# First loads of a two-colour feature transform: ten tiles from arrays with neighbouring rows, a 384 KB first load, weights of eight tiles in parts

**Trace summary.** The page is one execution under the profiler, slowest core; times in us unless marked ns, Lnnn a source line. Parts: engine busy times, 40 slices in busy tenths (PEclk is TensorE's granted clock), DMA queues, the critical chain, the costliest instruction groups (busy, mean ns, idle before and its releaser), DMA issues.

```text
span 165.1 us, 2093 instructions
## 1 busy us (share of the span) xinstructions
PE 159.2 (96%) x791; PEld 125.9 (76%) x791; DVE 141.2 (86%) x159; ACT 122.6 (74%) x79; POOL 2.2 (1%) x10
## 2 busy tenths in 40 slices
PE   6799999999999999999999999999999999999993
PEld 2386868888888886888888887888888888787871
DVE  0347697999995599999999999999999999977782
ACT  3148398999889999989999999969785996402110
POOL 5000000000000000000000000000000000000000
PEclk9999999999999999999999999999999999999999
DMA  4999999999999997999999663999888900000000
GB/s 131 299 408 411 410 417 416 427 408 404 427 423 419 415 419 244 387 423 421 415 425 421 272 248 83 413 324 345 359 324 326 385 2 0 2 0 4 4 1 1
DMA packets 8251, 48.12 MB, mean 291 GB/s; under 512 B 936, under 2 KB 1072, under 8 KB 3760
## 3 DMA queue, kind: packets, MB, share of 16 engines
q1 hardware_dynamic: 8152, 47.58, 72.6%
q10 hardware_dynamic: 88, 0.40, 1.0%
HBM read 47.97 MB, written 0.00 MB: 291 GB/s over the span
## 4 chain that ended last, share of the span: by engine, by line
PE 90%; DMA 5%; SPq 2%; DVE 1%; issue 0%
PE bank L676 86%; DMA raw<-x 5%; PE bank L353 2%; PE bank L690 1%; SPq L403 1%; PE bank L362 0%; PE bank L337 0%; DVE x_cast L575 0%; SPq L380 0%; SPq L389 0%; SPq L407 0%; PE bank L344 0%; PE bank L369 0%; PE bank L340 0%; PE bank L373 0%
## 5 line engine op out<-in xcount | busy, mean ns | idle before, releaser
L676 PE MATMUL bank<-x_cast,w_hi 128*128 128x512 f32 x320 | 100.7, 392 | 1.6 <-DVE x_cast L575 1.4
L676 PE MATMUL bank<-x_cast,w_lo 128*128 128x512 f32 x320 | 99.9, 389 | 0.0
L543 DVE SCALAR_TENSOR_TENSOR psq_acc<-raw,con,psq_acc 128x1024 f32<-128x1024 f32 x64 | 78.2, 1277 | 0.2 <-DMA raw<-x 0.2
L469 ACT ACTIVATE low_bits<-raw 128x4096 uint8<-128x4096 uint16 x20 | 72.3, 3616 | 2.0 <-DMA raw<-x 1.8
L676 PEld LDWEIGHTS bank<-x_cast,w_hi 128*128 128x128 f32 x320 | 59.6, 188 | 16.3 <-issue 2.0
L676 PEld LDWEIGHTS bank<-x_cast,w_lo 128*128 128x128 f32 x320 | 60.1, 188 | 12.6
L476 ACT CAST x_cast<-raw 128x2048 fp32r<-128x2048 f32 x19 | 36.3, 1910 | 9.5 <-PE bank L676 7.0
L531 DVE CAST x_cast<-raw 128x2048 fp32r<-128x2048 f32 x16 | 19.5, 1220 | 0.2 <-DMA raw<-x 0.2
L523 DVE TENSOR_TENSOR w_lo<-raw,w_hi 128x1024 fp32r<-128x1024 f32 x9 | 11.0, 1220 | 5.6 <-ACT w_hi L460 5.6
L575 DVE CAST x_cast<-raw 128x1024 fp32r<-128x1024 f32 (+1 forms) x11 | 6.9, 642 | 10.0 <-DMA raw<-slab 6.7
L460 ACT CAST w_hi<-raw 128x1024 fp32r<-128x1024 f32 x9 | 9.4, 1049 | 5.7 <-DMA raw<-w 5.7
(11 more groups left out here) (52 smaller groups left out, 30.4 us busy)
## 6 DMA issues: line engine op xcount, KB each, us to landing
raw<-x SPq DMA_DIRECT2D x35, 1024.0 KB, 7.5
raw<-x SPq DMA_DIRECT2D x9, 512.0 KB, 10.4
raw<-w SPq DMA_DIRECT2D x9, 512.0 KB, 9.5
side<-stm SPq DMA_DIRECT2D x1, 512.0 KB, 11.5
raw<-slab SPq DMA_DIRECT2D x1, 384.0 KB, 4.1
raw<-slab ACTq DMA_DIRECT2D x1, 384.0 KB, 5.9
raw<-w SPq DMA_DIRECT2D x1, 256.0 KB, 6.5
con<-consts SPq DMA_DIRECT2D x1, 249.0 KB, 9.8
```

The costliest lines, as they stand in the source:

```text
L469: nc.scalar.activation(low_bits[:, :, :], words.rearrange("p k (n h) -> p k n h", h=2)[:, :, :, 0], ACT.Copy, accum_out=low_sums[:, pair:p ...
L543: done = nc.vector.scalar_tensor_tensor(acc, x_raw[:, s % RING, kk], weight, acc, ALU.mult, ALU.add)
L676: return nc.tensor.matmul(bank[:, acc_bank(s // PER, m, b), :], (w_hi, w_lo)[part][:, tile_place(k), m * P:(m + 1) * P], x_cast[:, s % CAS ...
```

**Timings so far.**

| what | before |
|---|---|
| time, median of 3 | 167.25 us (167.03 to 167.67) |
| the profiled execution's own time | 166.88 us |
| its span | 165.1 us |
| TensorE matmuls busy | 159.2 us (96%) |
| VectorE busy | 141.2 us (86%) |
| ScalarE busy | 122.6 us (74%) |
| read from memory | 47.97 MB, mean 291 GB/s |
| TensorE's first product of the layer | starts at 7.24 us |

**Computes.**

```python
wp = wfts @ ft_w.T + ft_b          # (1024, 5120) @ (5120, 257), float32
bp = bfts @ ft_w.T + ft_b
w, wpsqt = wp[:, :256], wp[:, 256:]
b, bpsqt = bp[:, :256], bp[:, 256:]
acc = stm * concat([w, b]) + (1 - stm) * concat([b, w])
x = clip(acc, 0, 1)
x = clip(x @ l1_w.T + l1_b, 0, 1)  # 512 -> 32
x = clip(x @ l2_w.T + l2_b, 0, 1)  # 32 -> 32
x = x @ l3_w.T + l3_b              # 32 -> 1
return x + (wpsqt + bpsqt) * (stm - 0.5)
```

**Patch.** The slab becomes 384 KB over all 128 partitions in one load: the weights of tile 0 and the first 512 columns of its inputs. The other 512 columns of tile 0, the weights of tile 1 and the weights of each pair of tiles 2 to 7 come from arrays of their own, as do the inputs of tiles 1 to 9, in which the rows of one load stand next to each other in memory; before, they were cut out of the arrays of whole slots and chunks. The weights of tiles 4 to 7 (512 KB in one load, issued before tile 3) become two loads of 256 KB, issued after tile 3 and after tile 4. Tiles 0 and 1 are cast and multiplied by blocks of 512 columns. ScalarE rounds the weights of tiles 6 and 7 behind its first low-bit sum. The warm-up is 9 matmuls on a constant that the program has set, instead of 15 on a buffer that GpSimd fills.

```diff
-WARM = 15
+WARM = 9
 
 
 
 FIRST = 5
-FIRST_TILES = (slice(KC - 1, KC), slice(KC - KS, KC - 1), slice(0, KC - KS))
-FIRST_CASTS = [t + BLKS for t in range(FIRST * KS)]
+BY_BLOCKS = 2
+FIRST_CASTS = [t + 1 + min(t + 1, BY_BLOCKS) * (BLKS - 1) for t in range(FIRST * KS)]
+
+
+FIRST_CHUNKS = 2
+FIRST_TILES = (slice(KC - 1, KC), slice(KC - KS, KC - 1), slice(0, KC - KS),
+               slice(2 * KC - KS, 2 * KC), slice(KC, 2 * KC - KS))
...
+        def first_raw(part):
+            tiles = FIRST_TILES[part]
+            return w_raw[:, w_place(tiles.start // KC), tiles.start % KC:tiles.start % KC + tiles.stop - tiles.start]
...
-        def wait_tile(eng, t):
+        def wait_block(eng, t, b):
             if t == 0:
-                eng.wait_ge(slab_landed, 2 * 16)
+                eng.wait_ge((slab_landed, x_block_landed)[b], 16)
             else:
                 eng.wait_ge(x_first_landed[t - 1], 16)
+
+        def wait_tile(eng, t):
+            for b in range(BLKS if t == 0 else 1):
+                wait_block(eng, t, b)
...
-        def load_slab(eng, half):
-
-            rows = slice(half * P // 2, (half + 1) * P // 2)
-            eng.dma_start(raw[rows, W_END - KS * HALF:W_END + WIDE], slab[rows, :]).then_inc(slab_landed, 16)
...
-                if c >= W_RING:
-                    sp.wait_ge(lo_ready, c - W_RING + 1)
+                sp.wait_ge(lo_ready, c - W_RING + 1)
                 sp.dma_start(w_raw[:, w_place(c)], w[c]).then_inc(w_landed[c % W_RING], 16)
 
             def load_slot(s):
@@ -400,15 +407,22 @@
                 sp.dma_start(x_raw[:, s % RING], x[s]).then_inc(x_landed[s % RING], 16)
 
             def load_first(t):
-                sp.dma_start(x_raw[:, t // KS, t % KS], x[t // KS][:, t % KS]).then_inc(x_first_landed[t - 1], 16)
-
-            load_slab(sp, 0)
+                sp.dma_start(x_raw[:, t // KS, t % KS], x_first[t - 1]).then_inc(x_first_landed[t - 1], 16)
+
+            def load_first_weights(part):
+                dram = w_one if part == 1 else w_pairs[part - 2]
+                sp.dma_start(first_raw(part), dram).then_inc(w_first_landed[part - 1], 16)
+
+            sp.dma_start(raw[:, W_END - HALF:W_END + COLS], slab).then_inc(slab_landed, 16)
+            sp.dma_start(x_raw[:, 0, 0, COLS:WIDE], x_block).then_inc(x_block_landed, 16)
+            load_first_weights(1)
             load_first(1)
-            sp.dma_start(w_raw[:, w_place(0), 0:KC - KS], w[0][:, 0:KC - KS]).then_inc(w_first_landed, 16)
+            load_first_weights(2)
             load_first(2)
-            load_weights(1)
             load_first(3)
+            load_first_weights(3)
             load_first(4)
+            load_first_weights(4)
             load_first(5)
             sp.dma_start(con[:, :], consts).then_inc(con_landed, 16)
             load_first(6)
...
-            load_slab(act, 1)
-            act.wait_ge(slab_landed, 2 * 16)
-            for part, tiles in enumerate(FIRST_TILES):
-                if part == 2:
-                    act.wait_ge(w_first_landed, 16)
-                nc.scalar.copy(w_hi[:, tiles], w_raw[:, w_place(0), tiles]).then_inc(hi_first_ready, 1)
+            def first_hi_part(part):
+                act.wait_ge(slab_landed if part == 0 else w_first_landed[part - 1], 16)
+                nc.scalar.copy(w_hi[:, FIRST_TILES[part]], first_raw(part)).then_inc(hi_first_ready, 1)
+
+            for part in range(4):
+                first_hi_part(part)
...
+                if s == 1:
+                    first_hi_part(4)
...
-            wait_tile(dve, 0)
-            cast_first(0, slice(0, COLS))
-            cast_first(0, slice(COLS, WIDE))
-            first_lo_part(0).then_inc(lo_first_ready, 1)
-            wait_tile(dve, 1)
-            cast_first(1, slice(0, WIDE))
-            first_lo_part(1).then_inc(lo_first_ready, 1)
+            for t in range(BY_BLOCKS):
+                for b in range(BLKS):
+                    wait_block(dve, t, b)
+                    cast_first(t, slice(b * COLS, (b + 1) * COLS))
+                    if b == 0:
+                        first_lo_part(t).then_inc(lo_first_ready, 1)
             first_lo_part(2).then_inc(lo_ready, 1)
-            for t in range(KS, FIRST * KS):
-                if t == 2 * KS or t == 4 * KS:
-                    lo_part(t // KC)
+            for t in range(BY_BLOCKS, FIRST * KS):
+                if t == 2 * KS:
+                    first_lo_part(3).then_inc(lo_first_ready, 1)
+                if t == 3 * KS:
+                    first_lo_part(4).then_inc(lo_ready, 1)
+                if t == 4 * KS:
+                    lo_part(2)
                 wait_tile(dve, t)
                 cast_first(t, slice(0, WIDE))
...
-            pe.wait_ge(warm_set, 1)
+            some_w = nc.const_aps.tensor(1.0, [P, P], BF16)
+            some_x = nc.const_aps.tensor(1.0, [P, COLS], BF16)
             for _ in range(WARM):
-                some = diff[:, 0:BLOCK].bitcast(BF16)
-                nc.tensor.matmul(WARM_BANK, some[:, 0:P], some, start=True, stop=True)
-            pe.wait_ge(hi_first_ready, 1)
-            for b in range(BLKS):
-                pe.wait_ge(cast_first_ready, b + 1)
-                for m in range(MT):
-                    main_product(0, 0, m, 0, b)
-            pe.wait_ge(lo_first_ready, 1)
-            for m in range(MT):
+                nc.tensor.matmul(WARM_BANK, some_w, some_x, start=True, stop=True)
+            for t in range(BY_BLOCKS):
+                pe.wait_ge(hi_first_ready, t + 1)
                 for b in range(BLKS):
-                    main_product(0, 0, m, 1, b)
-            for t in range(1, CH_SLOTS * KS):
+                    pe.wait_ge(cast_first_ready, BLKS * t + b + 1)
+                    for part in range(2):
+                        if part == 1 and b == 0:
+                            pe.wait_ge(lo_first_ready, t + 1)
+                        for m in range(MT):
+                            last = main_product(0, t, m, part, b)
+            last.then_inc(main_done, 1)
+            for t in range(BY_BLOCKS, CH_SLOTS * KS):
                 pe.wait_ge(cast_first_ready, FIRST_CASTS[t])
-                pe.wait_ge(hi_first_ready, min(t + 1, 3))
+                pe.wait_ge(hi_first_ready, 3)
                 for part in range(2):
                     if part == 1:
-                        pe.wait_ge(*((lo_first_ready, 2) if t == 1 else (lo_ready, 1)))
+                        pe.wait_ge(lo_ready, 1)
...
-                if s < PER and s % CH_SLOTS == 0:
+                if s == CH_SLOTS:
+                    pe.wait_ge(lo_first_ready, 3)
+                elif s == CH_SLOTS + 1 or (s < PER and s % CH_SLOTS == 0):
                     pe.wait_ge(lo_ready, s // CH_SLOTS + 1)
...
-    slab = np.concatenate([w[0][:, KC - KS:].reshape(P, -1), x[0][:, 0]], axis=1)
+    w_tiles = w.transpose(0, 2, 1, 3).reshape(KT, P, HALF)
+    x_tiles = x[0:FIRST].transpose(0, 2, 1, 3).reshape(FIRST * KS, P, WIDE)
+    slab = np.concatenate([w_tiles[KC - 1], x_tiles[0][:, 0:COLS]], axis=1)
+    x_block = np.ascontiguousarray(x_tiles[0][:, COLS:WIDE])
+    x_first = np.ascontiguousarray(x_tiles[1:])
+    w_one = np.ascontiguousarray(w_tiles[KC - KS])
+    w_pairs = np.stack([np.concatenate([w_tiles[i] for i in range(tiles.start, tiles.stop)], axis=1)
+                        for tiles in FIRST_TILES[2:]])
```

More of the change, by code:

```diff
@@ L114, with build @@
 PAIRS = pairs_until(SLOTS)
-def build(nc, slab, x, w, consts, stm, out):
+def build(nc, slab, x_block, x_first, w_one, w_pairs, x, w, consts, stm, out):
     with ExitStack() as ctx:
@@ L181, in build @@
         slab_landed = sem("slab_landed")
+        x_block_landed = sem("x_block_landed")
         x_first_landed = [sem(f"x_first_landed{i}") for i in range(1, FIRST * KS)]
-        w_first_landed = sem("w_first_landed")
+        w_first_landed = [sem(f"w_first_landed{i}") for i in range(1, len(FIRST_TILES))]
         x_landed = [sem(f"x_landed{j}") for j in range(RING)]
@@ L186, in build @@
         ones_set = sem("ones_set")
-        warm_set = sem("warm_set")
         psq_w_zeroed = sem("psq_w_zeroed")
@@ L447, in _ @@
         def _(pool):
-            nc.gpsimd.memset(diff[:, 0:BLOCK].bitcast(BF16), 1.0).then_inc(warm_set, 1)
             nc.gpsimd.memset(ones[:, :], 1.0).then_inc(ones_set, 1)
@@ L458, in hi_part @@
             def hi_part(c):
-                act.wait_ge(w_landed[c % W_RING], 16 * (c // W_RING + (c % W_RING > 0)))
+                act.wait_ge(w_landed[c % W_RING], 16 * (c // W_RING))
                 nc.scalar.copy(w_hi[:, c * KC:(c + 1) * KC, :], w_raw[:, w_place(c)]).then_inc(hi_ready, 1)
@@ L496, in _ @@
                     cast_slot(s)
-                if s + 1 < PER and (s + 1) % CH_SLOTS == 0:
+                if s + 1 < PER and (s + 1) % CH_SLOTS == 0 and (s + 1) // CH_SLOTS >= FIRST_CHUNKS:
                     hi_part((s + 1) // CH_SLOTS)
@@ L521, in lo_part @@
             def lo_part(c):
-                dve.wait_ge(hi_ready, c)
```

(5 more changed lines are left out.)

**Effect.** The edit saved 0.64% of the run time.

| | before | after |
|---|---|---|
| time, median (lowest to highest) | 167.19 us (166.70 to 168.04), 8 runs | 166.23 us (165.66 to 166.99), 8 runs |
| ratio, 95% interval | | 0.9936 (0.9912 to 0.9960) |
| profiled execution, its span | 166.88 us, 165.1 us | 166.99 us, 165.2 us |
| the same, second profile of the kernel after | | 166.20 us, 164.4 us |
| first product of the layer | 7.24 us | 4.60 us |

The change makes the kernel about 1 us faster. The first profile of after caught the slowest of its eight executions, as long as the profile of before; so a second one, of 166.20 us, was taken later with the experiments and stands beside it.

A forecast was written before the change was run, and what follows sets the result against it. TensorE was taken to set the time, its gain limited by how much earlier later loads come: 1.2 us from the loads plus 0.3 us of slack at slot 6 made 1.5 us, so 165.7 us, range 164.7 to 167.2.

The forecast's parts named there:

- The first product starts at about 4.6 us, 2.6 us earlier.: Kernel start: first product needs 384 KB instead of 768 KB, there near 4.0 us, plus an estimated 0.5 us cast.
- A few tenths of new waits at tiles 1 and 2, so 2.2 us are left.: Up to tile 3: 512 KB less loaded removes the wait ending at 12.38 us; small new waits leave about 2.2 us.
- Behind that, slot 6 has 0.3 us of room, and the gain is as large as the loads get earlier.: At slot 6: cast ended at 30.59 us, TensorE wants it at 30.89 us; beyond 0.3 us, gain needs earlier loads.
- The slab's two half-partition loads make the slow stretch from 2 to 6 us; two thirds of 1.8 us come back.: Loads, 2 to 6 us: 252 and 215 GB/s against 416 lose 0.73 MB, or 1.8 us; 1.2 us counted as gain.
- The other side: rows of 1 to 3 KB move at 215 GB/s, 168.0 us.: First loads: 1.3 MB take 6.1 us instead of 5, slot 6 comes 1.1 us later, kernel takes 168.0 us.

**Why the prediction was right, and where it was off.**

The forecast was 165.7 us, and the kernel took 166.23 us: 1.0 us of gain, where 1.5 us had been added up.

The main cause of the measured outcome: TensorE multiplies tile 0 while it used to wait, because the slab lands 2.6 us earlier, and it is no longer held up at tile 3, because the first loads move more. By 10 us 2.7 to 3.0 MB are on the chip, in three profiles with these loads, instead of 2.5 MB, and the cast of tile 3 starts at 10.67 to 11.09 us instead of 12.40 us. So TensorE's unbroken run of products lies 0.6 to 1.0 us earlier, and the kernel ends about 1 us earlier (ratio 0.9936, interval 0.9912 to 0.9960).

Two parts of the change are both needed for that. With the slab put back into two loads of 64 partitions the kernel took 167.50 us (ratio 1.0009, 2.55 MB by 10 us). With the first tiles read out of the slot arrays again, rows apart, it took 167.62 us (1.0034, 2.35 MB). And with the slab in one load, but nothing else of the change, it took 167.00 us (0.9984, 2.64 MB): most of what the slab won was lost again by the loads behind it.

Point by point:

- *The first product starts at about 4.6 us, 2.6 us earlier.* Right: 4.60 us.
- *A few tenths of new waits at tiles 1 and 2, so 2.2 us are left.* This term was mis-sized. Tile 1 landed at 7.4 us, and TensorE waited 1.32 us for it (1.63 us in a second profile). From tile 1 to tile 2 it then took 2.12 us, against 1.82 us in before, since tile 2's cast ended only at 10.07 us: on VectorE it stands behind the low part of the weights of tiles 2 and 3. With the wait for tile 3 that fell away, 1.04 us was left (0.89 us in the second profile). The prediction had reckoned the slab's arrival from the rate of the loads, but not tile 1's, up to which both kernels load the same 1280 KB.
- *Behind that, slot 6 has 0.3 us of room, and the gain is as large as the loads get earlier.* The lack of room is right: in an execution of 166.20 us slot 6's cast ended at 29.98 us, an estimated 0.05 us before TensorE came to it, and in the slowest one TensorE waited 0.7 us there. But slot 6 does not hang on the earlier loads alone: its load is issued some 0.75 us after TensorE starts the first pair of sums (23.24 after 22.48 us in before, 22.19 after 21.44 us in after), so it moves with TensorE. And it is not what sets the usual gain: with the loads of slots 6 and 7 released 4.5 us earlier the kernel took 166.55 us, no less than after. The wait for tile 1 came first; that it left about as much as this step allowed is luck.
- *The slab's two half-partition loads make the slow stretch from 2 to 6 us; two thirds of 1.8 us come back.* The amount, 1.2 us, was at the upper end: 0.21 to 0.50 MB more by 10 us is 0.5 to 1.2 us at 416 GB/s. The cause named was only a part of it: with the halves back the gain was gone, but with the rows apart it was gone too. The step that failed is the silent one: rows that lie apart were taken to cost nothing, because from 8 to 10 us they moved 416 GB/s. In the first microseconds they do cost: 137 GB/s from 4 to 6 us with the slot arrays, 167 GB/s out of own arrays with the rows spread to 8 and 4 KB, against 243 to 346 GB/s in six profiles with neighbouring rows. (With a slab of 768 KB in one load, part of which still landed in this stretch, rows apart behind it moved 265 GB/s.)
- *The other side: rows of 1 to 3 KB move at 215 GB/s, 168.0 us.* Did not happen: 290 and 346 GB/s.

What the half partitions do is also stated by the Trainium skill: "SBUF — State Buffer", section "Door 1: The DMA port swizzle", says that the partitions 0 to 63 reach only half of the ports that loads write through, and "DMA: Bandwidth & Descriptors", section "Rules for kernel authors", advises one transfer over 128 partitions instead of two halves. The traces agree in direction: 224 to 252 GB/s from 2 to 4 us in three profiles with halves, 267 to 342 GB/s in seven with the slab over all partitions. How much of the cost is the ports is not shown, since a half also took 0.58 us to issue, against 0.41 us for the slab in one load, so that the loads behind it started later.

The warm-up on a constant lies off the path: it started at 0.78 us instead of 1.32 us, and where it was still running when the slab's first cast ended (in the second profile), the wait of 1.63 us for tile 1 took that up. The weights in parts, the products by blocks and the shorter warm-up were not tried alone. Why tile 1 lands so late in the kernel after, 5.3 us after its issue, and why rows apart are slow at the start alone, stays open.

**What to carry to other kernels.**

When the first product can start earlier, add up the landing of the next tile and the one after it too: the start counts only as far as those come earlier. Make the first load go over all 128 partitions at once, give the first tiles arrays in which their rows are neighbours, and change both together: here either part without the other measured as no gain. Read the rate of the loads microsecond by microsecond at the start, since a rate from later in the kernel does not hold there.

**What was not expected of the hardware.**

Rows at a distance of 8 KB (4 KB for the weights) were slow only in the first 8 us: 137 GB/s from 4 to 6 us, and 419 GB/s from 8 to 10 us in the same run. "DMA: Bandwidth & Descriptors" of the Trainium skill, section "Latency and other measured facts", lists row distances only from 512 KiB on, and no run here shows those.

A wait for one tile can cost twice. After standing still for 2.70 us (and 2.18 us in another run) right behind a few products, TensorE's granted clock fell to 0.50, that is 1.2 GHz, and the next 56 matmuls took 14.56 us instead of 13.41 us; after waits of 1.32 and 1.63 us it stayed at 1.00. That the clock is gated by activity is also in the Trainium skill, "TensorE: Matmul & The Clock Gate", section "What's actually happening". The clock column does not show every slow stretch: with the slab in two halves on two queues the eight matmuls of tile 0 took 3.75 us (5.82 to 9.57 us) with 1.00 in that column, against 2.09 us in the kernel after.
